# Moving one block sum and the transposes of late units within TensorE's order in a recommender kernel

**Profile.** The page is one execution under the profiler, slowest core; times in us unless marked ns, Lnnn a source line. Parts: engine busy times, 40 slices in busy tenths (PEclk is TensorE's granted clock), DMA queues, the critical chain, the costliest instruction groups (busy, mean ns, idle before and its releaser), DMA issues.

```text
span 194.2 us, 8803 instructions
## 1 busy us (share of the span) xinstructions
PE 181.0 (93%) x3815; PEld 157.7 (81%) x3815; DVE 137.3 (71%) x307; ACT 144.9 (75%) x349; POOL 123.8 (64%) x134
## 2 busy tenths in 40 slices
PE   6999999869669959999999999989999999999985
PEld 6999999749557738878898877868888879889984
DVE  2007799994499999999996499977765796693100
ACT  2499977549848997899868879979677797776333
POOL 3777787877777777777777777777777777000000
PEclk9999999999999997999999999999999999999999
DMA  6991111111123334427211411331141114010100
GB/s 182 311 339 33 27 29 24 29 25 30 27 51 64 84 83 75 118 54 177 50 30 30 81 30 30 50 58 30 32 83 32 30 32 75 17 23 14 29 3 0
DMA packets 16520, 12.26 MB, mean 63 GB/s; under 512 B 12513, under 2 KB 12897, under 8 KB 16482
## 3 DMA queue, kind: packets, MB, share of 16 engines
q1 hardware_dynamic: 12242, 7.44, 15.1%
q0 software_dynamic: 4096, 4.20, 11.2%
q10 hardware_dynamic: 144, 0.07, 0.1%
HBM read 9.59 MB, written 0.00 MB: 49 GB/s over the span
## 4 chain that ended last, share of the span: by engine, by line
POOL 47%; PE 31%; issue 16%; DMA 3%; ACT 2%; DVE 0%; ACTq 0%
POOL rows L626 47%; PE psum L458 13%; PE psum L220 7%; PE psum L545 3%; PE psum L527 3%; DMA rows<-table,idx 2%; PE psum L480 2%; PE psum L516 2%; PE psum L190 1%; DMA t_sb<-ids 1%; ACT t_sb L261 1%; PE psum L562 1%; DVE acc_sb L465 0%; ACT acc_sb L731 0%; ACT xx L271 0%
## 5 line engine op out<-in xcount | busy, mean ns | idle before, releaser
L626 POOL DMA_INDIRECT rows<-table,idx x128 | 123.1, 962 | 40.8 <-issue 38.7
L288 DVE TENSOR_TENSOR prod<-psum,xx 128x256 f32<-128x256 f32 (+3 forms) x160 | 85.7, 603 | 22.2 <-ACT xx L271 12.0
L261 ACT ACTIVATE t_sb<-psum 64x308 f32<-64x308 f32 (+1 forms) x180 | 76.4, 425 | 10.2 <-PE psum L205 3.9
L458 PE MATMUL psum<-coef,t_sb 128*64 128x128 f32 (+1 forms) x954 | 53.7, 275 | 0.0
L458 PEld LDWEIGHTS psum<-coef,t_sb 128*64 128x64 f32 (+1 forms) x954 | 47.4, 131 | 4.3 <-issue 4.1
L220 PE MATMUL psum<-prod,xx 64*32 64x154 f32 x1920 | 42.4, 300 | 2.0 <-ACT coef L731 0.9
L257 DVE COPY t_sb<-psum 64x308 f32<-64x308 f32 x64 | 30.8, 481 | 10.8 <-PE psum L220 9.5
L220 PEld LDWEIGHTS psum<-prod,xx 64*32 64x32 f32 x1920 | 30.7, 107 | 9.4 <-issue 5.9
L271 ACT ACTIVATE xx<-psum 128x256 f32<-128x256 f32 x32 | 12.3, 386 | 11.0 <-PE psum L190 10.6
L190 PE MATMUL psum<-ident,rows 128*128 128x128 f32 x64 | 13.6, 295 | 3.1 <-DVE prod L288 2.0
L358 DVE TENSOR_TENSOR t_sb<-t_sb,coef 128x64 f32<-128x64 f32 (+8 forms) x63 | 15.8, 321 | 0.2
(11 more groups left out here) (39 smaller groups left out, 120.9 us busy)
## 6 DMA issues: line engine op xcount, KB each, us to landing
rows<-table,idx POOLq DMA_INDIRECT x128, 2.7
t_sb<-t_sb SPq DMA_DIRECT2D x28, 64.0 KB
w_sb<-w1t SPq DMA_DIRECT2D x3, 512.0 KB, 6.9
t_sb<-w0x SPq DMA_DIRECT2D x1, 768.0 KB, 10.3
w0g_sb<-w0g SPq DMA_DIRECT2D x1, 512.0 KB, 9.2
w_sb<-top SPq DMA_DIRECT2D x2, 256.0 KB
w_sb<-top SPq DMA_DIRECT2D x1, 512.0 KB
w_sb<-w1t SPq DMA_DIRECT2D x1, 384.0 KB, 4.7
```

Source lines behind the costliest of these rows:

```text
L261: copy_t(act, lambda o, i: act.activation(o, i, ACT.Copy), 0, u, v)
L288: return dve.tensor_tensor(at(p, col, out), at(psum, XT[g] * BANK + a, first), at(x, x0 + b, second), ALU.mult)
L458: return pe.matmul(bank(ACC, half * O, O, j, width), t_sb[:, c:c + width], w, start=i < places, stop=i >= n - places, tile_position=(0, j))
L626: pool.indirect_dma_start(rows[:, c:c + D], None, table[:, :], bass.IndirectOffsetOnAxis(ap=idx[:, g:g + 1], axis=0))\
```

**Starting point.**

| What | Before |
|---|---|
| Time, median of 3 runs (lowest to highest) | 197.07 us (195.07 to 198.37) |
| Span of the profiled execution | 194.2 us |
| TensorE matmul busy (PE) | 181.0 us, 93% |
| ScalarE busy (ACT) | 144.9 us, 75% |
| VectorE busy (DVE) | 137.3 us, 71% |
| GpSimd busy (POOL) | 123.8 us, 64% |
| Mean granted clock of TensorE | 0.991 |

**Reference program.**

```python
e = jnp.stack([tbl_0[ids[:, 0]], ..., tbl_31[ids[:, 31]]], axis=1)   # 512 x 32 x 64
def _cin_layer(X, prev_x, W, b):
    x_i = jnp.einsum('bmd,bhd->bmhd', X, prev_x).reshape(bsz, m * h, d)
    return jnp.einsum('oc,bcd->bod', W, x_i) + b[None, :, None]
# two layers of 128 outputs; z = both layers' outputs summed over d, concatenated
h = jnp.concatenate([z, dense_ctx], axis=1)
h = jnp.maximum(h @ W_top1 + b_top1, 0.0)
h = jnp.maximum(h @ W_top2 + b_top2, 0.0)
y = h @ W_top3
```

**Modification.** On TensorE the sum of block 0 moves from behind unit 4 to ahead of it, and ScalarE copies the block's bank one half unit earlier to match. The next unit's rows were transposed ahead of a half's matmuls in units 2 to 10 and behind them in unit 11; now they are ahead in units 2 to 8, and in units 9 to 11 they come behind the matmuls, the contraction and the first dense layer. ScalarE's order follows.

```diff
-        EVEN = 12
+        EVEN, LATE = 12, 9
 ...
             for u in range(2, EVEN):
                 b = u // 2 - 1
+                if u == 4:
+                    sum_z(pe, 0)
                 for g in range(2):
                     if b == 0:
                         contract(pe, b, 2 * (u % 2) + g)
-                    if u < EVEN - 1:
+                    if u < LATE:
                         transpose_rows(pe, u + 1, g)
                     t_half(pe, u, g)
-                    if u == EVEN - 1:
-                        transpose_rows(pe, u + 1, g)
                     if b > 0:
                         contract(pe, b, 2 * (u % 2) + g)
                     if g == 0 and top_step(u, 7) is not None:
                         l1(pe, top_step(u, 7))
+                    if u >= LATE:
+                        transpose_rows(pe, u + 1, g)
 ...
-                if u % 2 == 0 and b >= 1:
+                if u % 2 == 0 and b >= 2:
                     sum_z(pe, b - 1)
 ...
             for u in range(2, EVEN):
-                if u % 2 == 0 and u >= 4:
+                if u % 2 == 0 and u >= 6:
                     copy_acc(act, plain, u // 2 - 2)
                 for g in range(2):
-                    if u < EVEN - 1:
+                    if u < LATE:
                         fields_in(u + 1, g)
-                        copies(u, g)
-                    else:
-                        copies(u, g)
-                        fields_in(u + 1, g)
+                    if (u, g) == (3, 1):
+                        copy_acc(act, plain, 0)
+                    copies(u, g)
                     if g == 0 and top_step(u, 7) is not None:
                         l1_relu(act, top_step(u, 7))
+                    if u >= LATE:
+                        fields_in(u + 1, g)
```

**Outcome.** New time over old: 0.9911, so faster.

| | Before | After |
|---|---|---|
| Median of 22 runs each (lowest to highest) | 196.56 us (195.07 to 198.37) | 195.26 us (193.01 to 198.16) |
| Ratio, 95% interval | | 0.9911 (0.9887 to 0.9936) |
| Span of the profiled execution | 194.2 us | 191.2 us |
| TensorE matmul busy (PE) | 181.0 us | 178.5 us |
| Mean granted clock | 0.991 | 1.000 |

The change is faster by 0.9%, or 1.75 us by the ratio (196.56 x 0.0089).

The account below looks back on a forecast made before the run. TensorE, with work back to back from unit 2 to the last sums, was taken to set the end, less what VectorE holds back; 1.0 + 0.9 = 1.9 us off 197.07 us gives 195.2 us, range 193.5 to 197.2.

Parts of the forecast that it names:

- the wait for rows: Transposes of unit 11's second half wait 0.92 us for gathered rows; put behind the contraction, they lose this wait.
- The clock behind the gap: Ahead of unit 4's first half: the moved sum cuts TensorE's 1.95 us wait to about 1.2, saving 1.2 us lost at clock 0.50.
- the 0.5 us that the sum leaves free: At 80.99 us on TensorE: the sum leaves its old place, another 0.5 us.
- VectorE takes part of it back: At the transposes at 88.17 us: VectorE is busy without pause, so TensorE is earlier by about 1.0 us, not 1.7.
- The sum of the gains: Over the whole kernel: 1.0 + 0.9 = 1.9 us, from 197.07 to 195.2 us.
- The other side: Units 9 on: TensorE waits some 0.5 us in six half units, clock falls, 199 us; slower by over 2%: chance 0.03.

Follow-up runs that it names:

- the first experiments: Follow-up runs made ahead of the last two; the kernel before, run beside them, had medians of 196.63 us at clock 1.000 and 196.69 us at 0.991.

**Why the prediction was right.**

The time was forecast as 195.2 us and measured as 195.26 us. That it agrees so closely is in part luck: the forecast took 1.9 us off a median of 197.07 us from 3 runs, which is 196.56 us over 22 runs. The gain is 1.75 us by the ratio and 1.30 us between the medians. The steps held to different degrees.

**The main cause.** The kernel before was held by the landing of gathered rows. From about 42 us on GpSimd begins a gather every 1.25 us without a pause, and TensorE had the transposes of a coming unit at the head of each half unit; those of unit 11's second half waited 0.92 us for rows. In the profiled execution of before the chain of work that ended last runs along the gathers until those rows land (47% of the span is GpSimd), so that time won by TensorE ahead of that point would have been lost there again; after the change GpSimd has 2% of that chain. The change takes the rows' hold away by putting the transposes behind the half unit's work, and keeps TensorE's clock up behind the gap ahead of unit 4. Each ratio here is to runs of the kernel before that were made beside it:

| Ratio to before (95% interval) | Sum in its old place | Sum in the gap |
|---|---|---|
| Early transposes, all gathers | 1 (the kernel before) | 0.9999 (0.9963 to 1.0034) |
| Late transposes from unit 9 | 0.9963 (0.9923 to 1.0002) | 0.9911 (0.9887 to 0.9936) |
| Early transposes, four gathers left out, so that rows land about 5 us earlier (an estimate: four times 1.25 us) | 0.9922 (0.9886 to 0.9958) | 0.9853 (0.9802 to 0.9904) |

The moved sum alone gains nothing clear (at most 0.4% by its interval). With the rows out of the way it does: by the late order in the second line, and in the last line with the order of before and only the rows earlier. In each of these two lines the intervals overlap a little, so no line shows it alone. The runs' mean clocks say the same. In the kernel before, runs at 1.000 and at 0.991 took 196.63 and 196.69 us by the median; with the change they took 194.47 (14 runs) and 195.29 us (3), and with the rows earlier and the sum in its old place 194.34 (4) and 195.16 us (5). That the wait for rows grows when the sum alone is moved was not seen: the one profiled run of that kernel came to those transposes late. It had them at 128.24 us all the same, and before had them at 128.09 us.

**The clock behind the gap: right.** Said was that the sum in the gap ahead of unit 4 keeps TensorE's clock at its upper level. Before, TensorE waited 1.95 us for VectorE, and then a half unit's matmuls took 2.30 us at a granted clock of 0.50 (1.2 GHz). With the sum in the gap it waited 1.31 us (about 1.2 had been forecast) and they took 1.43 us at 1.00 (2.4 GHz). With late transposes, the old sum left in its place and matmuls of the same size and no use in the gap, the clock was 1.00 too, and TensorE needed the same 14.88 us as with the change from there to unit 7; the ratio was 0.9908 (0.9872 to 0.9945). So up to unit 7 it is the clock that pays, and not the 0.5 us that the sum leaves free. In the time this is less sure, as that interval overlaps with the one of the late transposes alone; and in the one trace TensorE came late, so that its wait was 0.97 us. The Trainium skill, "TensorE: Matmul & The Clock Gate", section "What's actually happening", says that the clock takes one of two levels, 1.2 or 2.4 GHz, and nothing between; the stretches here agree, with 0.50 and 1.00 (a stretch that holds a change shows a mean of both).

**VectorE takes part of it back: right.** Forecast was that 1.7 us fall free on TensorE and 1.0 us remain. Between the transposes ahead of unit 4 and those of unit 7's first half the change needs 14.88 us, before it was 15.87 us: 0.99 us. 14.88 is four times 3.72 us, the distance at which VectorE begins the products of one half unit after another. With the squares left out of the products of units 5 to 7, which makes a half's products 0.33 us shorter, it was 14.58 us; then ScalarE's copies were waited for, 0.41 us.

**The wait for rows: right that it goes, mis-sized as a gain.** The prediction counted its full 0.92 us. The late order puts VectorE's input later in turn, and two waits for VectorE's copies came up, 0.29 and 0.22 us. With the late transposes alone the kernel gained 0.7 us by the ratio, not 0.92, and the interval (0.9923 to 1.0002) is too wide to tell the two apart.

**The sum of the gains: right in size, wrong in kind.** The prediction added 1.0 us for the moved sum and 0.9 us for the wait as if each stood alone. The ratio gives 1.75 us, but of the two parts the first was worth nothing without the second: had only the sum been moved, the same addition would have said 1.0 us, a ratio of 0.995, and the measured interval is 0.9963 to 1.0034. The missing step was to ask what a TensorE that is 1.0 us earlier meets next: a wait for rows that it has before the change already. That the forecast came out is owed to the change having both parts.

**The other side: it exists and is small.** The forecast's way to a slower kernel was that late transposes leave VectorE one half unit, and that TensorE waits 0.5 us in each of six. It waited in two of them, 0.51 us in all, and the mean clock in that trace was 1.000.

**What stays open.** Behind unit 7 the change gains 1.09 us more up to the third dense layer behind unit 11 (transposes of unit 7 1.89 us earlier, that layer 2.98 us earlier). The wait for rows less the two new ones makes 0.41 us of it. Another 0.43 us are the matmuls of unit 8's first half, 1.89 us before and 1.46 us after, with no wait named in either trace. In the other traces they took 1.30 us (the sum moved alone) to 1.82 us (the sum moved, rows earlier), so this part varies without the late order and may not belong to the change. Leaving out four gathers gained 0.8% (1.5 us) without the moved sum, more than the 0.92 us of the wait; why is not known.

**What to carry to other kernels.**

Before adding up gains along one engine's order, look for the next place where that engine waits for something with a rhythm of its own, a stream of gathers for instance: what is gained ahead of it is given back there. Such a hold can show up in two ways, as it did here: runs with a better clock are no faster (196.63 against 196.69 us), and the chain of work that ended last runs along the other engine. A gap that can't be closed may still be worth filling, since a low clock behind it costs time on top of the wait (here 1.2 us on top of 1.95 us), and work that must be done anyway is the best filler.

**What the runs showed of the hardware.**

The clock's fall is not certain for a given wait. Ahead of unit 2 TensorE waits 1.25 to 1.34 us for VectorE's copy in every trace. Behind it the same 16 matmuls took 1.10 us before and 1.09 us after the change, but 1.98 us in the trace with the sum moved alone and in the one with matmuls of no use in the gap. This is the stretch in the run with the sum moved alone:

```profile
57.70:61.00 3.30, 3.21 (x30) 3.25 (x32) 3.30 (x7) 0.00 (x0) 2.39 (x4) 0.50 0.50 80
```

The granted clock was 0.50 there, after a wait of 1.31 us. With the change 14 of all 22 runs had a mean clock of 1.000, of the kernel before 9 of the 29 that were run beside the first experiments. So a fall is rarer with the change. The mean doesn't say where in a run the clock fell; whether it still falls behind that gap in some runs was not seen.

The gathers kept their rhythm through all of this: these are GpSimd's last ones before the change and with it.

```profile
163.15 0.94 POOL L626 DMA_INDIRECT rows<-table,idx  x1 [0.30 <-issue]
164.40 0.95 POOL L626 DMA_INDIRECT rows<-table,idx  x1 [0.30 <-issue]
```

```profile
162.83 0.94 POOL L626 DMA_INDIRECT rows<-table,idx  x1 [0.30 <-issue]
164.08 0.94 POOL L626 DMA_INDIRECT rows<-table,idx  x1 [0.31 <-issue]
```

With the change the last rows are transposed at 167.15 us, 3.07 us after the last gather begins on GpSimd. In the profile of before the median from issue to landing is 2.7 us, and the rows that TensorE waited for took 3.61 us. So the rows are close again: by the median, as an estimate, TensorE can become some 0.4 us earlier there before it waits for them. The Trainium skill, "DMA: Bandwidth & Descriptors", section "Anatomy of one DMA — SWDGE (gpsimd) path", gives about 2.0 us as the fixed part of a transfer on this path; the median of 2.7 us for these gathers is more.
